# Polynomial attention on 64x64 blocks, and a second cross-attention that squares its context first

## The diff under test

In the polynomial attention the keys, not the queries, are now split by pairs of heads, scores are formed for each 64-token sequence by itself, four units for a pair of tiles in place of eight, and the product with the values takes 64 columns of weights at a time; the values are laid out as diagonal blocks, for which half of them are moved between partitions by DMA. Statistics, normalisation and the pieces of all engines are reordered. The zero fill is cut in 16 pieces, issued by GpSimd, one for each pair. In the second cross-attention the product of the context with itself (256x256 for each sequence, the Gram matrix) is formed first and then multiplied with x; the transposed context is no longer loaded. GpSimd's loop is unrolled, which lets the gathers read their indices directly. VectorE's normalisation moves ahead of its row maximum.

```diff
@@ -42,7 +42,7 @@
...
-ZERO_TILES = 12
+ZERO_TILES = 9
...
-        k2 = ph.sb("k2", [P, 2, 2, KC, 2, P], F32R)
-        q2 = ph.sb("q2", [P, 2, 2, KC, 2, 2, P], F32R)
-        v = ph.sb("v", [P, 2, 2, H, D1])
-        square = ph.sb("square", [P, 2, 4, P])
-        w = ph.sb("w", [P, 2, 4, 4, P])
+        q2 = ph.sb("q2", [P, 2, 2, KC, 2, P], F32R)
+        k2 = ph.sb("k2", [P, 2, 2, KC, 2, 2, 2, T], F32R)
+        v = ph.sb("v", [P, 2, 2, 2, HG, 2, D1])
+        vs = ph.sb("vs", [P, 2, 2, E])
+        square = ph.sb("square", [P, 2, 8, T])
+        w = ph.sb("w", [P, 4, 4, P])
...
-            for n in range(NS // ZERO_TILES):
-                sp.dma_start(lists[n, :, :, :], zero[:, :].unsqueeze(1).to_broadcast([P, ZERO_TILES, E]))\
-                    .then_inc(c.zeroed, 16)
...
+                        for i in range(2):
+                            sp.dma_start(v[there, pp, i, b, :, 1 - b, 0:D],
+                                         vs[here, pp, i, :].rearrange("p (h m d) -> p h m d", h=HG, m=2)[:, :, 1 - b, :])\
+                                .then_inc(v_moved[pp], 16)
...
+            for s in range(NP):
+                par = s % 2
+                pool.wait_ge(var_ready, s + 1)
+                nc.gpsimd.tensor_scalar(rstd[:, par, 0, :], mv[:, par, :, 1], LN_EPS, None,
+                                        ALU.add).then_inc(eps_added, 1)
...
+                pool.dma_start(lists[s, :, :, :], zero[:, :].unsqueeze(1).to_broadcast([P, ZERO_TILES, E]))\
+                    .then_inc(c.zeroed, 16)
...
+            def weighted(a, j):
+                dve.wait_ge(square_ready, 4 * a + j + 1)
+                wait(dve, pv_done, 4 * (a - 1) + j + 1)
+                nc.vector.scalar_tensor_tensor(w[:, j, :, :].rearrange("p n (b t) -> p (n b) t", b=2),
+                                               square[:, j % 2, :, :], 1.0,
+                                               mask[:, :].unsqueeze(1).to_broadcast([P, 8, T]),
                                                ALU.add, ALU.mult).then_inc(w_ready, 1)
...
             def step(s, par):
                 p, a, e = s - 1, s - 2, s - 3
                 pp = 1 - par
+                if live(e, NP):
+                    dve.wait_ge(pv_done, 4 * e + 4)
+                    for i in range(2):
+                        normalised_heads(e, i)
                 if live(p, NP):
                     dve.wait_ge(xT_high, p + 1)
                     nc.vector.tensor_tensor(xT[:, 1, :, :], ps_a[:, :].rearrange("p (k t) -> p k t", k=KC),
                                             xT[:, 0, :, :], ALU.subtract).then_inc(xT_ready, 1)
+                if live(s, NP):
+                    for i in range(2):
+                        nc.vector.bn_stats(stats[:, i, :], X[:, 2 * s + i, :]).then_inc(stats_done, 1)
+                    for i in range(2):
+                        wait_apart(dve, stats_done, 2 * s + i + 1, c.passed_dve)
+                        ins = nc.vector.bn_aggr(mv[:, par, i, :], stats[:, i, :])
+                    ins.then_inc(var_ready, 1)
                 if live(a, NP):
+                    weighted(a, 0)
+                    weighted(a, 1)
                 if live(p, NP):
                     dve.wait_ge(q_high, p + 1)
+                    nc.vector.tensor_tensor(q2[:, pp, 1, :, :, :],
+                                            ps_b[:, :].rearrange("p (g i t) -> p g i t", g=KC, i=2),
+                                            q2[:, pp, 0, :, :, :], ALU.subtract).then_inc(q_ready, 1)
+                if live(a, NP):
+                    weighted(a, 2)
+                    weighted(a, 3)
+                if live(e, NP):
+                    for i in range(2):
+                        added(e, i)
+                if live(s, NP):
+                    dve.wait_ge(rstd_ready, s + 1)
+                    wait(dve, xT_done, s - 1)
+                    for i in range(2):
+                        ins = nc.vector.tensor_scalar(xn[:, par, i, :], X[:, 2 * s + i, :], mv[:, par, i, 0:1],
+                                                      rstd[:, par, 1, i:i + 1], ALU.subtract, ALU.mult)
+                    ins.then_inc(xn_ready, 1)
+                if live(p, NP):
+                    dve.wait_ge(k_high, p + 1)
                     for g in range(KC):
                         for h2 in range(2):
                             ins = nc.vector.scalar_tensor_tensor(
+                                k2[:, pp, 1, g, :, :, h2, :].rearrange("p i b t -> p (i b) t"),
+                                ps_a[:, g * 2 * P:(g + 1) * 2 * P].rearrange("p (n t) -> p n t", t=T),
+                                in_pair[:, h2:h2 + 1],
+                                k2[:, pp, 0, g, :, :, h2, :].rearrange("p i b t -> p (i b) t"),
+                                ALU.mult, ALU.subtract)
+                    ins.then_inc(k_ready, 1)
...
+            def values(p, pp):
+                act.wait_ge(v_done, p + 1)
...
+                nc.scalar.activation(vs[:, pp, :, :], ps_b[:, :].rearrange("p (i e) -> p i e", i=2), ACT.Copy)\
+                    .then_inc(vs_ready, 1)
+                for b in range(2):
+                    rows = slice(b * T, (b + 1) * T)
+                    ins = nc.scalar.activation(v[rows, pp, :, b, :, b, 0:D],
+                                               ps_b[rows, :].rearrange("p (i h m d) -> p i h m d", i=2, h=HG, m=2)
+                                               [:, :, :, b, :], ACT.Copy)
+                ins.then_inc(v_ready, 1)
...
+            def scores(a, ap):
+
+                pe.wait_ge(k_ready, a + 1)
+                pe.wait_ge(q_ready, a + 1)
+                if live(a - 1, NP):
+                    wait_apart(pe, square_ready, 4 * a, passed_pe)
+                for i in range(2):
+                    for g in range(KC):
+                        for b in range(2):
+                            for n, (x, z) in enumerate(THREE_PASSES):
+                                for j in range(4):
+                                    rows = slice(32 * j, 32 * (j + 1))
+                                    first = (2 * i + g) * P + b * T
+                                    mm = nc.tensor.matmul(ps_s[j][:, first:first + T],
+                                                          k2[rows, ap, x, g, i, b, :, :].rearrange("p h t -> p (h t)"),
+                                                          q2[rows, ap, z, g, i, b * T:(b + 1) * T],
+                                                          start=(n == 0), stop=(n == 2))
+                                    if i == 1 and g == KC - 1 and b == 1 and n == 2:
+                                        mm.then_inc(s_done, 1)
+
+            def attended(a, ap, j):
+                pe.wait_ge(w_ready, 4 * a + j + 1)
+                if j == 0:
+                    pe.wait_ge(v_ready, a + 1)
...
+                    wait(pe, x_updated, 2 * a)
+                for i in range(2):
+                    for g in range(KC):
+                        hh = 4 * g + j
+                        for b in range(2):
+                            mm = nc.tensor.matmul(ps_o[i][b * T:(b + 1) * T, hh * 2 * D1:(hh + 1) * 2 * D1],
+                                                  w[:, j, 2 * i + g, b * T:(b + 1) * T],
+                                                  v[:, ap, i, b, hh, :, :].rearrange("p m d -> p (m d)"),
+                                                  start=True, stop=True)
                 mm.then_inc(pv_done, 1)
...
                 if live(p, NP):
                     pe.wait_ge(xn_ready, p + 1)
+                    wait(pe, k_ready, p)
                     for k in range(KC):
                         for i in range(2):
                             mm = nc.tensor.transpose(ps_a[:, (2 * k + i) * P:(2 * k + i + 1) * P],
                                                      xn[:, pp, i, k * P:(k + 1) * P], c.ident[:, :])
                     mm.then_inc(xT_done, 1)
                 if live(a, NP):
+                    scores(a, ap)
                 if live(e, NP):
+                    heads_transposed(e, 0)
+                    heads_transposed(e, 1)
                 if live(p, NP):
                     pe.wait_ge(xT_ready, p + 1)
+                    wait(pe, v_ready, p)
+                    keys_or_queries(ps_b, 0, 0)
+                    keys_or_queries(ps_b, 0, 1).then_inc(q_done, 1)
                 if live(e, NP):
+                    projected_heads(e, 0)
+                    projected_heads(e, 1)
                 if live(p, NP):
+                    keys_or_queries(ps_a, E, 0)
+                    keys_or_queries(ps_a, E, 1).then_inc(k_done, 1)
+                if live(a, NP):
+                    attended(a, ap, 0)
+                    attended(a, ap, 1)
                 if live(p, NP):
+                    pe.wait_ge(q_ready, p + 1)
                     values(0)
                     values(1).then_inc(v_done, 1)
                 if live(a, NP):
+                    attended(a, ap, 2)
```

(130 more changed lines are left out.)

169 lines of the change are left out of this document (54 added, 115 removed).

## What the kernel has to compute

```python
def _L0_attn_ref(hidden_states, Wq, Wk, Wv, Wo):      # 16 heads of 16
    q = proj(Wq) * d ** (-0.5); k = proj(Wk); v = proj(Wv)
    s = jnp.einsum('bhqd,bhkd->bhqk', q, k)
    attn = 1.0 + s + 0.5 * s * s
    attn = jnp.where(causal, attn, 0.0)
    o = jnp.einsum('bhqk,bhkd->bhqd', attn, v)
    z = jnp.sum(attn, axis=-1, keepdims=True) + EPS
    return (o / z).transpose(0, 2, 1, 3).reshape(b, t, dim) @ Wo.T

def _L1_xattn_ref(qm, km, vm):                        # 256 context rows
    qkm = jnp.einsum('bqd,bkd->bqk', qm, km) * scale  # no softmax on qkm
    out = jnp.einsum('bqk,bkd->bqd', qkm, vm)
    return jax.nn.softmax(out, axis=-1)

x = x + _L0_xattn_ref(_layernorm(x), ctx_1024, ctx_1024, ...)
x = x + _L0_attn_ref(_layernorm(x), ...)
x = x + _L0_ffn_ref(_layernorm(x), ...)               # 16 experts, 4 for each token, and a shared one
x = x + _L1_xattn_ref(_layernorm(x), ctx_1024, ctx_1024)
x = x + _L1_attn_ref(_layernorm(x), ...)
x = x + _L1_ffn_ref(_layernorm(x), ...)
```

## Baseline

| | before |
|---|---|
| median of 3 runs, us | 2753.49 |
| profiled execution, us | 2751.94 |
| its span, us | 2749.8 |
| mean granted TensorE clock | 0.887 |
| TensorE busy, whole span | 2279.5 us (83%) |
| VectorE / ScalarE / GpSimd busy | 56% / 37% / 33% |
| polynomial attention: masking L709, squaring L786 | 82.6 us, 70.4 us |
| second cross-attention: matmuls L1918, L1934 | 108.5 us, 62.2 us |
| second cross-attention: VectorE's wait for the inverse deviation before L151 | 62.4 us (46.7 + 15.7) |
| DMA in the second cross-attention, 1950 to 2000 us | 0.70 busy, 237 GB/s |

### Its profile

How to read it: one execution, slowest core, us unless ns; L and a number is a source line. 1 busy time by engine, 2 the same in 40 slices (tenths; PEclk the granted TensorE clock), 3 DMA queues, 4 the chain that set the end, 5 groups by cost and what they waited for, 6 DMA issues and landing times. The chain is left out here.

```text
span 2749.8 us, 57515 instructions
## 1 busy us (share of the span) xinstructions
PE 2279.5 (83%) x18682; PEld 1688.5 (61%) x18695; DVE 1526.9 (56%) x4278; ACT 1013.9 (37%) x2151; POOL 902.0 (33%) x1095
## 2 busy tenths in 40 slices
PE   5999999999699985189999999995876888757774
PEld 4777777777599985146555555554655778623332
DVE  4666666766477745722233333334554777577773
ACT  3666665666355530001022222221112555434443
POOL 3444444444101003077200000007773343205555
PEclk9999999999799975589999999995556999879996
DMA  3001000010440001155222222226662000100001
GB/s 117 28 26 34 26 26 26 27 33 18 142 151 0 0 9 54 70 195 192 78 77 76 77 78 76 78 67 225 227 218 87 9 8 8 38 0 1 0 0 61
DMA packets 149445, 183.05 MB, mean 67 GB/s; under 512 B 48369, under 2 KB 125042, under 8 KB 148082
## 3 DMA queue, kind: packets, MB, share of 16 engines
q1 hardware_dynamic: 113602, 116.86, 13.6%
q0 software_dynamic: 12288, 33.57, 3.4%
q10 hardware_dynamic: 23472, 31.54, 3.3%
HBM read 116.90 MB, written 62.91 MB: 65 GB/s over the span
## 5 line engine op out<-in xcount | busy, mean ns | idle before, releaser
L1785 PE MATMUL ex_ps_h<-moew_w,ex_xT 128*128 x576 | 288.3, 623 | 20.6 <-DVE ex_xT L1843 9.7
L427 ACT ACTIVATE xa_prob<-xa_neg_s,xa_neg_max 128x256 f32<-128x256 f32 x512 | 224.5, 499 | 128.5 <-DVE xa_neg_max L314 128.4
L1838 DVE TENSOR_TENSOR ex_g<-ex_act_g,ex_ps_h 128x256 f32<-128x256 f32 x144 | 60.6, 421 | 312.1 <-ACT ex_act_g L1818 312.1
L314 DVE CUSTOM_DVE_ANT_0 xa_neg_s<-xa_ps_s,xa_mask 128x256 f32<-128x256 f32 x512 | 191.1, 421 | 37.5 <-PE xa_ps_s L481 24.4
L1898 POOL COPY xb_idx<-moe_slot 128x4 int32 (+1 forms) x32 | 5.7, 178 | 527.2 <-POOLq L76 527.2
L1785 PEld LDWEIGHTS ex_ps_h<-moew_w,ex_xT 128*128 128x128 f32 x576 | 98.5, 191 | 124.5 <-issue 124.5
L434 ACT ACTIVATE xa_probT<-xa_ps_s 128x512 f32<-128x512 f32 x256 | 151.9, 593 | 56.8 <-PE xa_ps_s L492 55.3
L510 PEld LDWEIGHTS xa_ps_o<-xa_v,xa_probT 128*64 128x64 f32 x4096 | 143.3, 140 | 47.8 <-issue 39.9
L510 PE MATMUL xa_ps_o<-xa_v,xa_probT 128*64 128x34 f32 x4096 | 172.3, 229 | 0.2 <-ACT xa_probT L434 0.2
L492 PE MATMUL xa_ps_s<-g_ident,xa_prob 128*128 128x128 f32 x1024 | 163.9, 283 | 1.9 <-ACT xa_prob L427 1.7
L1818 ACT ACTIVATE ex_act_g<-ex_ps_h 128x256 f32<-128x256 f32 x144 | 55.2, 383 | 295.1 <-PE ex_ps_h L1785 295.1
(11 more groups left out here) (296 smaller groups left out, 5083.7 us busy)
## 6 DMA issues: line engine op xcount, KB each, us to landing
expert_rows<-sa_zero SPq DMA_DIRECT2D x12, 1536.0 KB, 14.3
ex_xg<-expert_rows SPq DMA_DIRECT2D x144, 128.0 KB, 2.0
expert_outs<-ex_y ACTq DMA_DIRECT2D x144, 128.0 KB, 1.7
xa_ctxT<-in_ctxT_dram SPq DMA_DIRECT2D x32, 512.0 KB, 3.6
xb_ctxT<-in_ctxT_dram SPq DMA_DIRECT2D x32, 512.0 KB, 4.9
xb_ctx_rows<-in_ctx_rows_dram SPq DMA_DIRECT2D x32, 512.0 KB, 3.9
moew_w<-in_moe_w_dram ACTq DMA_DIRECT2D x8, 1024.0 KB, 5.5
g_x<-in_x_dram SPq DMA_DIRECT2D x4, 1024.0 KB, 9.5
```

The lines of the kernel that those rows point to most:

```text
L314: ins = nc.vector.tensor_tensor_reduce(neg_s[:, u % 2, g, :], ps_s[j][:, g * S:(g + 1) * S], mask[:, b, :], -1.0, 3e38, ALU.add, ALU.min, ...
L427: ins = nc.scalar.activation(prob[:, u % 2, i, :], neg_s[:, u % 2, i, :], ACT.Exp, bias=neg_max[:, u % 2, i:i + 1], scale=-1.0)
L1785: mm = nc.tensor.matmul(ps_h[1 - par][:, :], xT[:, 1 - par, k, :], c.w1[:, own, k, :], start=(k == 0), stop=(k == KC - 1))
```

## Timing with the edit

New time over old: 0.977, so faster.

The changed kernel takes 2689.02 us (median of 4 runs, 2684.85 to 2692.80) against 2752.55 us before in the same comparison: a ratio of 0.977, with an interval of 0.974 to 0.980. The profiled execution has a span of 2683.1 us.

A forecast was written before the change was run, and what follows sets the result against it. TensorE was taken to bound the polynomial attention and GpSimd to pace the second cross-attention. Gains of 50 us (attention), 3 us (its head) and 26 us (cross-attention) gave 2674 us, between 2618 and 2730.

The forecast's parts named there:

- 26 us from the second cross-attention: Second cross-attention: unrolling removes most gather idle time, so a tile falls from 6.6 to 5.8 us, 0.8 x 32.
- the product of weights and values on TensorE: Polynomial attention: takes 133.3 us, against 39.1 in softmax attention's 64x64 blocks; TensorE nets some 80 us less listed time.
- 13.1 us a pair, some 50 us: Polynomial attention: a pair of tiles falls from about 16.2 to 13.1 us, a gain of 3.1 x 16.
- about 1 us of waiting in each pair: Polynomial attention: new waiting per pair, because scores stand in one piece between the splitting of keys and queries.
- 3 us from the head of the stage, with the zero fill gone: Polynomial attention's head: the zero fill leaves it, gaining 3 us more.
- GpSimd set the pace: Second cross-attention before the change: GpSimd sets 6.6 us a tile, with gathers of 1.02 us each and idle time before them.
- The strongest way to the other side, a clock that stays at half: Second cross-attention: Gram matmuls need about 7 us, a tile 9.5; costs 93 us, total about 2793. No separate chance given.
- the 4 us forecast: Second cross-attention: the Gram matrix's eight matmuls, 2048 columns a tile, cost 4 us by the experts' matmul times.

## Looking back

### Why the prediction was right in total and wrong in two of its parts

The forecast was 2674 us, in a range of 2618 to 2730, as 50 us from the polynomial attention's steady part, 3 us from its head, and 26 us from the second cross-attention. Measured were 2689 us, 63.5 us less than before. The direction and the range held; the parts did not all hold. That the attention's stage came out near its 53 us (58.0 us less in the profile) is partly luck: an end of the stage that I had not counted made up for a head that gave nothing.

**The main cause, as forecast: the product of weights and values on TensorE.** With the changed attention alone, and the old cross-attention, the kernel took 0.976 of the time of before, the same as with the whole change (0.977). In that stage the product fell from 133.3 to 35.9 us, while the scores rose from 32.8 to 47.0 us. That this product was the bound was shown by changing it alone in the old kernel: issued as 64 columns at a time, with every mask and square left in place, it fell to 82.0 us, and the kernel from 2753.8 to 2716.9 us. So 34.0 us of the stage's 58.0 us come with loads of 64 columns that go to the two halves of the array in turn, and what is left, 24.0 us, is what the halved blocks and the reordering add; these two were not tried apart. The Trainium skill, TensorEngine Tiling (Array Packing), Key Properties, says that different tiles of the array can load weights and multiply in parallel. This trace fits that, since the product with twice as many loads of half the columns took 0.62 of the time; but no run here sends two such loads in a row to the same half, so that the halves overlap is argued and not shown.

**"13.1 us a pair, some 50 us": the size is near, the reason is off.** A pair takes 13.6 us, and the time from the first square to the last fell by 47.5 us (250.2 to 202.7). I expected about 1 us of waiting in each pair. TensorE waits for nearly nothing there; it loses clock instead. Behind most unbroken runs of 96 scores the granted clock falls to half, and the 12 query matmuls take 2.9 us where the 12 key matmuls, at full clock, take 1.8. When the scores were split in two halves the clock was 0.97 and 1.00 in the later stretches (0.86 from 800 to 850 us), but the kernel got no faster (2698.6 us): the scores ended later, the product waited, and a pair took 14.1 us even at a clock of 1.00. So two limits lie close together in this stage, TensorE at its lowered clock and the chain from scores to product, and with this order the second came in place of the first.

**"3 us from the head of the stage, with the zero fill gone": nothing.** From the issue of the last small load to the first square 25.7 us passed before and 25.8 us after. This step failed. ScalarE waited 12.1 us for that load before and 12.4 us after: the zeros, issued behind the weights, had not held them up. The wait before, then after:

```profile
start us, us, engine line op out<-in xcount [idle before <-releaser]
...
733.25 1.48 ACT L796 ACTIVATE sa_wqkv<-sa_wqkv 128x1536 fp32r<-128x1536 f32 x1 [12.11 <-DMA sa_in_pair<-in_sa_in_pair_dram]
...
737.30 1.48 ACT L833 ACTIVATE sa_wqkv<-sa_wqkv 128x1536 fp32r<-128x1536 f32 x1 [12.37 <-DMA sa_in_pair<-in_sa_in_pair_dram]
```

I hadn't counted the stage's end, which is 10.6 us shorter: from the last square to the router's first copy 26.8 us passed before and 16.2 us after. That is the main cause again: with the old kernel's product alone issued as 64 columns at a time it was 16.9 us, so 9.9 of the 34.0 us above lie here. In the kernel before, the last 56 records of the product, from 1003.6 us on, took 12.1 us at a clock of 0.50.

**"26 us from the second cross-attention": nothing that the totals show.** This step failed too. I summed the unrolled gathers and the Gram matrix as one gain. The unrolled gathers alone bring 25 us (2664.3 us, against 2689.6 with the attention alone); that GpSimd set the pace was right. They don't remove the issue gaps, which stay at 0.3 us each; they remove GpSimd's index copy and the 0.8 us behind it in each tile. The rest of the change gives the gain back in two ways. First, the normalisation was moved ahead of the row maximum, where it no longer covers the wait for the exponential; VectorE and GpSimd then wait for each other in a ring of 6.5 us, where I had put 5.8. With that order put back the kernel took 2678.4 us, 0.972 of before in place of 0.977. Second, the product that ends a tile stands behind 3.7 us of Gram matmuls; moved ahead of them, with the old normalisation order kept, the gathers ran at the pace of the kernel without the Gram matrix (188.4 and 187.9 us from first to last), and the kernel took 2672.4 us. That is still 8 us more than with the unrolled gathers alone, and no run shows where these go.

**The strongest way to the other side, a clock that stays at half: it did not come.** With the Gram matrix the clock rose from 0.53 to 1.00, and the Gram matmuls cost 3.7 us a tile, near the 4 us forecast. But the work that they replaced was no bound, so TensorE's faster clock bought nothing.

### What to carry to other kernels

When a product is bound by loading its weights, count the loads and how many columns each has, and see whether two halves of the array can take them in turn: here this alone was worth 37 us. A change of several parts wants each part timed by itself: one of 25 us was hidden because its neighbour gave it back. Before moving a piece in an engine's order, see which wait it covers where it stands.

### What the runs showed of the hardware

- A product whose loads have 64 columns and go to the two halves of the array in turn costs less than half as much a record as one with loads of 128: 133.3 us for 1024 records of 128 columns (0.13 us each), 82.0 us for 2048 of 64 columns (0.04 us each).
- TensorE's clock can fall while the engine is listed as busy all the time: 1.00 during 96 scores of 32 rows and 64 columns, then 0.53 for 3.5 us. With the scores in two runs of 48 it was 0.86 from 800 to 850 us, 0.97 and 1.00 in the two stretches behind. In the old kernel, whose scores have 256 columns, it was 1.00 from 800 to 950 us.
- A transfer of 1.1 MB issued by GpSimd for every pair (1.05 us of its time each) landed in 5.6 us in the median, where each of the 12 transfers of 1.5 MB, issued in a row, landed in 14.3 us.
